# Opening chain in two token halves, with fewer warm-up products

**Profiler page.** How to read it: one execution, slowest core, us unless ns; L and a number is a source line. 1 busy time by engine, 2 the same in 40 slices (tenths; PEclk the granted TensorE clock), 3 DMA queues, 4 the chain that set the end, 5 groups by cost and what they waited for, 6 DMA issues and landing times.

```text
span 219.4 us, 3943 instructions; the slowest of 8 cores (217.1 to 219.4 us)
## 1 busy us (share of the span) xinstructions
PE 203.7 (93%) x1396; PEld 177.7 (81%) x1396; DVE 167.5 (76%) x320; ACT 163.6 (75%) x324; POOL 131.7 (60%) x113
## 2 busy tenths in 40 slices
PE   7999998999896699999999999999799996889994
PEld 6799897999784487867889999899797764658893
DVE  2557899975698999399889865879579999986203
ACT  2488666999989989759463899678999996684310
POOL 2118477899636107497969998732891058425591
PEclk9999999999999789999999999999999999999999
DMA  4898799946189425989923613489916847000001
GB/s 119 258 334 169 177 253 301 299 186 247 42 175 312 114 46 142 269 186 324 329 84 96 224 66 96 111 228 329 330 40 209 210 167 248 7 0 0 3 0 48
DMA packets 13315, 37.17 MB, mean 169 GB/s; under 512 B 1328, under 2 KB 2672, under 8 KB 12528
## 3 DMA queue, kind: packets, MB, share of 16 engines
q1 hardware_dynamic: 13296, 36.93, 56.9%
HBM read 36.59 MB, written 0.33 MB: 168 GB/s over the span
## 4 chain that ended last, share of the span: by engine, by line
PE 42%; ACT 21%; DVE 20%; DMA 8%; issue 4%; SPq 3%; POOL 0%; DVEq 0%; ACTq 0%
PE pf L661 11%; PE ph L161 9%; DMA wraw<-w_xz 8%; PE po L612 7%; PE pxy L161 5%; DVE xt L927 4%; DVE dec L943 4%; PE pz L161 4%; PE pxy L599 4%; ACT dec L802 4%; ACT L821 3%; ACT dec L804 3%; ACT h L821 2%; DVE pxy L964 2%; DVE xf L1003 2%
## 5 line engine op out<-in xcount | busy, mean ns | idle before, releaser
L451 POOL TENSOR_TENSOR wlo<-wraw,whi 128x512 fp32r<-128x512 f32 x32 | 42.6, 1353 | 15.5 <-DVE whi L918 15.5
L661 PE MATMUL pf<-w2raw,h 128*128 128x256 f32 x192 | 44.2, 382 | 0.7 <-ACT h L821 0.7
L927 DVE SCALAR_TENSOR_TENSOR xt<-pxy,par,xt 128x255 f32<-128x255 f32 (+2 forms) x96 | 38.7, 469 | 4.1 <-ACT xt L771 4.1
L661 PEld LDWEIGHTS pf<-w2raw,h 128*128 128x128 f32 x192 | 35.5, 190 | 6.2 <-ACT h L821 1.5
L802 ACT ACTIVATE dec<-srow,tokpar 128x256 f32<-128x256 f32 x64 | 31.8, 496 | 9.4 <-DVE dec L957 9.3
L457 POOL TENSOR_TENSOR w1lo<-w1raw,w1hi 128x1024 fp32r<-128x1024 f32 x10 | 24.2, 2416 | 18.8 <-DVE w1hi L924 18.8
L612 PE MATMUL po<-oraw,yg 128*128 128x256 f32 x128 | 31.3, 387 | 2.3 <-DVE yg L973 2.1
L943 DVE TENSOR_TENSOR dec<-dec,pz 128x768 f32<-128x768 f32 x32 | 29.6, 947 | 2.8 <-ACT dec L804 2.8
L612 PEld LDWEIGHTS po<-oraw,yg 128*128 128x128 f32 x128 | 23.2, 189 | 7.0 <-DVE yg L973 3.7
L599 PE MATMUL pxy<-dec,xtok 128*64 128x256 f32 (+1 forms) x256 | 25.3, 337 | 3.1 <-DVE dec L943 3.0
L821 ACT ACTIVATE h<-ph,par 128x256 f32<-128x256 f32 x48 | 19.9, 475 | 9.2 <-PE ph L161 8.1
(11 more groups left out here) (123 smaller groups left out, 473.7 us busy)
## 6 DMA issues: line engine op xcount, KB each, us to landing
wraw<-w_xz SPq DMA_DIRECT2D x16, 512.0 KB, 8.8
srow<-cs_rows SPq DMA_DIRECT2D x16, 512.0 KB, 6.4
w2raw<-w SPq DMA_DIRECT2D x6, 1024.0 KB, 11.6
w1raw<-w SPq DMA_DIRECT2D x10, 512.0 KB, 7.6
oraw<-w_out SPq DMA_DIRECT2D x16, 257.0 KB, 7.5
lrow<-ln_rows SPq DMA_DIRECT2D x5, 384.0 KB, 7.1
w1raw<-w SPq DMA_DIRECT2D x3, 256.0 KB, 6.2
dec<-w_bcdt SPq DMA_DIRECT2D x1, 384.0 KB, 7.8
```

Source lines behind the costliest of these rows:

```text
L451: pool.tensor_tensor(wlo[:, q % 2, part], wraw[:, q % 3, part], whi[:, q % 2, part].bitcast(F32), ALU.subtract).then_inc(w_split, 1)
L661: last = pe.matmul(pf[:, t * DM:(t + 1) * DM], h[:, j, t * P:(t + 1) * P], w2raw[:, l % 2, j, :], start=(j == t == 0), stop=(j == KH - 1), ...
L927: return dve.scalar_tensor_tensor(dst[:, k:TOK], src[:, 0:TOK - k], par[:, p0 + TAPS - 1 - k:p0 + TAPS - k], dst[:, k:TOK], ALU.mult, ALU.add)
```

**Timings so far.**

| | before |
|---|---|
| median of 3 runs | 221.17 us (221.14 to 221.49) |
| profiled execution, time | 221.15 us |
| profiled execution, span of its slowest core (core 3) | 219.4 us |
| spans of the 8 cores | 217.1 to 219.4 us |
| granted clock, core 3 | 0.992 |
| TensorE busy | 203.7 us (93%) |
| VectorE busy | 167.5 us (76%) |
| ScalarE busy | 163.6 us (75%) |
| GpSimd busy | 131.7 us (60%) |

**Task.**

```python
xn = layernorm(x)                      # no gain, no bias
z, xbc, dt = split(xn @ W_in)          # 4096, 4096 + 2*128, 64 columns
xbc = silu(causal_conv1d(xbc, 4 taps)) # x, B, C
dt = softplus(dt + dt_bias)
y = ssd(x, dt, A, B, C) + D * x        # 64 heads of 64, state 128
attn = rmsnorm(y * silu(z)) * norm_w @ W_out
m = xn
for i in range(6):                     # W1: 256 -> 1024, W2: 1024 -> 256
    m = gelu(m @ W1[i].T + b1[i]) @ W2[i].T + b2[i] + m
    if i < 5: m = layernorm(m) * g[i] + b[i]
out = x + attn + m
```

**Patch.** The statistics, the power, the normalised rows, the transposes, `xhi` and `xlo` are made for each half of the tokens (128) with semaphores counted by half, and the transposes of the two halves go to two PSUM banks. `WARM` goes from 7 to 5, `FILL` from 3 products of 256 columns to 1 of 128. TensorE's first products wait for `xhi` alone, and for `xlo` ahead of the second group of products. VectorE instead of ScalarE makes the high part of the first w1 piece, between the two halves of `xlo`.

```diff
--- before.py
+++ after.py
@@ -39,8 +39,8 @@
 EPS = 1e-5
 TINY = 1.2e-38
 NEVER = 1e30
-WARM = 7
-FILL = 3
+WARM = 5
+FILL = 1
 
 GROUP = 8
 ORDER = [(kind, g * GROUP + i) for g in range(NQ // GROUP) for kind in "AB" for i in range(GROUP)]
@@ -315,7 +315,7 @@
         rms_done = sem("rms_done")
 
         w1_open_in = [sem(f"w1_open_in{i}") for i in range(5)]
-        w1_open_hi = sem("w1_open_hi")
+        w1_open_hi = [sem(f"w1_open_hi{i}") for i in range(5)]
         w1_open_lo = sem("w1_open_lo")
         w1_hi_done = [sem(f"w1_hi_done{i}") for i in range(2)]
         w1_split = [sem(f"w1_split{i}") for i in range(2)]
@@ -502,8 +502,10 @@
             pool.memset(sqacc[:], 0.0).then_inc(sqacc_set, 1)
             pool.wait_ge(mhalf_set, 1)
             pool.wait_ge(eps_set, 1)
-            pool.wait_ge(vare_done, 1)
-            pool.tensor_tensor(rstd[:], vare[:], mhalf[:], ALU.pow).then_inc(rstd_done, 1)
+            for t in range(T):
+                pool.wait_ge(vare_done, t + 1)
+                pool.tensor_tensor(rstd[:, t:t + 1], vare[:, t:t + 1], mhalf[:, t:t + 1],
+                                   ALU.pow).then_inc(rstd_done, 1)
             for q in range(2):
                 for m in range(2):
                     w_lo(q, m)
@@ -631,16 +633,18 @@
                     tiles = [j for j in duo[i] if part.start <= j < part.stop]
                     if not tiles:
                         continue
-                    pe.wait_ge(w1_open_hi, n + 1)
+                    pe.wait_ge(w1_open_hi[n], 1)
                     if duo[i][0] >= 4:
                         pe.wait_ge(gelu_done, duo[i][0] - 2)
-                    for j in tiles:
-                        dst = ph[j % 4 // 2][:, j % 2 * TOK:(j % 2 + 1) * TOK]
-                        for k in range(KD):
-                            pe.matmul(dst, w1hi[:, j, k], xhi[:, k, :], start=(k == 0 and j == tiles[0]), stop=False,
-                                      skip_group_check=True)
-                            pe.matmul(dst, w1hi[:, j, k], xlo[:, k, :], start=False, stop=False,
-                                      skip_group_check=True)
+                    for x in (xhi, xlo):
+                        if n == 0 and x is xlo:
+                            pe.wait_ge(xlo_done, T)
+                        for j in tiles:
+                            dst = ph[j % 4 // 2][:, j % 2 * TOK:(j % 2 + 1) * TOK]
+                            for k in range(KD):
+                                pe.matmul(dst, w1hi[:, j, k], x[:, k, :],
+                                          start=(x is xhi and k == 0 and j == tiles[0]), stop=False,
+                                          skip_group_check=True)
                     pe.wait_ge(w1_open_lo, n + 1)
                     for j in tiles:
                         dst = ph[j % 4 // 2][:, j % 2 * TOK:(j % 2 + 1) * TOK]
@@ -677,15 +681,14 @@
             for _ in range(WARM):
                 pe.matmul(pf[:, 0:TOK], ones[:, 0:P], ones[:], start=True, stop=True)
             pe.wait_ge(ident_in, 16)
-            pe.wait_ge(xn_done, T)
-            for k in range(KD):
-                for t in range(T):
-                    last = pe.transpose(pxy[0][:, k * TOK + t * P:k * TOK + (t + 1) * P],
-                                        xn[:, t, k * P:(k + 1) * P], ident)
-            last.then_inc(xt_done, 1)
+            for t in range(T):
+                pe.wait_ge(xn_done, t + 1)
+                for k in range(KD):
+                    last = pe.transpose(pxy[t][:, k * P:(k + 1) * P], xn[:, t, k * P:(k + 1) * P], ident)
+                last.then_inc(xt_done, 1)
             for _ in range(FILL):
-                pe.matmul(pf[:, 0:TOK], ones[:, 0:P], ones[:], start=True, stop=True)
-            pe.wait_ge(xlo_done, 1)
+                pe.matmul(pf[:, 0:P], ones[:, 0:P], ones[:, 0:P], start=True, stop=True)
+            pe.wait_ge(xhi_done, T)
             for i in range(4):
                 open_first(i)
             pe.wait_ge(bc_split, 1)
@@ -829,14 +832,16 @@
 
             act.wait_ge(tiny_set, 1)
             act.activation(rms[:, 0:1], tiny[:], ACT.Gelu).then_inc(gelu_loaded, 1)
-            act.wait_ge(xt_done, 1)
-            act.copy(xhi[:].rearrange("p k t -> p (k t)"), pxy[0][:]).then_inc(xhi_done, 1)
+            xt_rows = [pxy[t][:, 0:DM].rearrange("p (k t) -> p k t", k=KD) for t in range(T)]
+            for t in range(T):
+                ts = slice(t * P, (t + 1) * P)
+                act.wait_ge(xt_done, t + 1)
+                act.copy(xhi[:, :, ts], xt_rows[t]).then_inc(xhi_done, 1)
 
             def opening_hi(i):
                 act.wait_ge(w1_open_in[i], 16)
-                act.copy(w1hi[:, opening[i]], w1raw[:, opening[i]]).then_inc(w1_open_hi, 1)
-
-            opening_hi(0)
+                act.copy(w1hi[:, opening[i]], w1raw[:, opening[i]]).then_inc(w1_open_hi[i], 1)
+
             opening_hi(1)
             opening_hi(2)
             opening_hi(3)
@@ -1013,17 +1018,26 @@
             for t in range(T):
                 dve.wait_ge(stats_done, t + 1)
                 dve.bn_aggr(mv[:, t, :], stats[:, t, :]).then_inc(mv_done, 1)
-            dve.wait_ge(mv_done, T)
-            dve.tensor_scalar(vare[:], mv[:, :, 1], EPS, None, ALU.add).then_inc(vare_done, 1)
-            dve.wait_ge(rstd_done, 1)
+                dve.wait_ge(mv_done, t + 1)
+                dve.tensor_scalar(vare[:, t:t + 1], mv[:, t, 1:2], EPS, None, ALU.add).then_inc(vare_done, 1)
             for t in range(T):
+                dve.wait_ge(rstd_done, t + 1)
                 dve.tensor_scalar(xn[:, t, :], hid[:, t, :], mv[:, t, 0:1], rstd[:, t:t + 1],
                                   ALU.subtract, ALU.mult).then_inc(xn_done, 1)
-            dve.wait_ge(xhi_done, 1)
-            dve.tensor_tensor(xlo[:].rearrange("p k t -> p (k t)"), pxy[0][:],
-                              xhi[:].rearrange("p k t -> p (k t)").bitcast(F32), ALU.subtract).then_inc(xlo_done, 1)
+            xt_rows = [pxy[t][:, 0:DM].rearrange("p (k t) -> p k t", k=KD) for t in range(T)]
+
+            def open_lo(t):
+                ts = slice(t * P, (t + 1) * P)
+                dve.wait_ge(xhi_done, t + 1)
+                dve.tensor_tensor(xlo[:, :, ts], xt_rows[t], xhi[:, :, ts].bitcast(F32),
+                                  ALU.subtract).then_inc(xlo_done, 1)
+
+            open_lo(0)
+            dve.wait_ge(w1_open_in[0], 16)
+            dve.tensor_copy(w1hi[:, opening[0]], w1raw[:, opening[0]]).then_inc(w1_open_hi[0], 1)
+            open_lo(1)
             for i, m in enumerate(opening):
-                dve.wait_ge(w1_open_hi, i + 1)
+                dve.wait_ge(w1_open_hi[i], 1)
                 dve.tensor_tensor(w1lo[:, m], w1raw[:, m], w1hi[:, m].bitcast(F32),
                                   ALU.subtract).then_inc(w1_open_lo, 1)
             dve.wait_ge(bc_hi_done, 1)
```

**Effect.** The kernel needs nearly the same time, 0.4% less.

| | before | after |
|---|---|---|
| median of 8 runs of each | 221.22 us | 220.57 us |
| ratio after / before | | 0.996, 95% interval 0.9943 to 0.9978 |
| profiled execution, time | 221.15 us | 219.69 us |
| span of its slowest core | 219.4 us (core 3) | 217.9 us (core 7) |
| spans of the 8 cores | 217.1 to 219.4 us | 215.7 to 217.9 us |

The account below looks back on a forecast made before the run. The prediction took a chain of single pieces of work to bound the opening, then the third weight block's transfer. Of 0.9 us won at the first product, 0 to 0.3 us would remain: 221.0 us, range 220.2 to 222.3.

Parts of the forecast that it names:

- The start of the first product: Opening: TensorE's first product was put near 8.2 us, 0.9 us earlier than its 9.10 us before.
- The parts: Opening: GpSimd's two powers 0.70 us each at most, half copy 0.3 us instead of 0.59, no wait for low part.
- What is left after the B/C weights: After ScalarE and VectorE convert the B and C weights, an estimated 0.3 us of the gain is left.
- the first tile's queue on VectorE: Low parts and first weight difference queue behind the new cast on VectorE; the first tile gains about 0.5 us.
- The step that failed: Third weight block: its transfer lands at 25.41 us regardless, so 0.3 us won earlier only lengthens VectorE's 0.43 us idle time.
- The other side, TensorE's clock: Opening products: five warm-ups may delay the clock's rise by microseconds, giving about 222.3 us; chance of slower by over 0.2%: 0.28.
- The likeliest case: Whole kernel: the gain stays hidden and the time is within 0.2% of before; chance 0.37.
- The forecast's sum: Whole kernel: a gain of 0 to 0.3 us in all.

**Why the prediction was right in direction and too small.**

**The cause of the measured gain.** The new order of the opening (the layer norm, the transposes and the high part made for half the tokens at a time, first products that wait for `xhi` alone, the first w1 piece's high part on VectorE) with fewer filler products starts the first product 1.06 us earlier after the first statistics (3.98 us for 5.04, medians of 8 cores). 0.67 us of this is won ahead of the first transposes (2.35 us for 3.02) and 0.39 us between them and the first product (1.62 us for 2.02); what the smaller copy, the dropped wait for `xlo` and the moved cast each bring of the second part was not measured apart. With `WARM` and `FILL` put back to 7 and 3 and the new order kept, the first product came 4.20 us after the statistics, so the order carries most of the gain; with `WARM` and `FILL` cut and the old order kept, it came after 5.00 us, so the cut alone carries none. Of the 1.06 us, 0.74 us is left at the first B/C product (`po<-xhi,bc_hi`, 10.27 us after the statistics for 11.01). From there to the first transposes of the MLP (`ph<-cst,u`) it passes undiminished, because the path is TensorE's unbroken row of products: that interval is 19.36 us before and 19.29 after. With two filler products put into this row it grew to 20.1 to 20.2 us on five cores whose clock was full over this row, about by the 0.87 us that the fillers take; with 0.61 us of extra work on VectorE ahead of the third weight block's cast it stayed at 19.24 and 19.54 us (19.22 to 19.52 on the cores of after). Both were read on intervals; what the two delays do to the time of the whole kernel is not shown.

**The start of the first product** was forecast as about 0.9 us earlier, near 8.2 us. Right: 8.06 us on the profiled core, 7.84 us in the median. The parts were right too: two powers of GpSimd end at about 6.36 us (6.16 before), the copies of the two halves take 0.83 us together for 0.59 but the first starts at 6.88 us for 7.74, and the low part is off the path to the first product.

**What is left after the B/C weights** of the 0.9 us was estimated as 0.3 us; it is 0.74 us, 0.88 us if times are counted from the start of the span. This term of the forecast was less than half its size. I had charged the first tile's queue on VectorE and then the conversion of the B/C weights in full. But those conversions stand behind the first layer's work in ScalarE's and VectorE's queues and came earlier with it. What does take something back is transfers: on core 6 of after, ScalarE stood still for 1.24 and 0.62 us before two pieces of w1, and TensorE for 0.38 us:

```profile
8.85 0.62 ACT L843 CAST w1hi<-w1raw 128x512 fp32r<-128x512 f32 x1 [1.24 <-DMA w1raw<-w]
10.09 0.62 ACT L843 CAST w1hi<-w1raw 128x512 fp32r<-128x512 f32 x1 [0.62 <-DMA w1raw<-w]
```

```profile
11.59 0.71 PE L645 MATMUL ph<-xhi,w1hi 128*128 128x256 f32 x4 [0.38 <-ACT h L824]
```

On cores where the pieces came in time, the interval from first product to B/C product was 5.89 us; the median is 6.23.

**The step that failed** is the claim that the path goes from a transfer at 25.41 us over VectorE's cast of the third weight block, so that anything won ahead of it only lengthens its idle time. It failed twice over. First, of the 8 cores of before only the profiled one waited for that transfer (0.43 us); on the other seven the cast followed VectorE's previous instruction, a scan, without a wait (0.72 or 0.73 us from start to start). And on those seven the next link was TensorE already: the cast of the fourth block waited 0.53 to 0.72 us for block 1's z projection, as on core 6 of before:

```profile
30.21 0.69 DVE L918 CAST whi<-wraw 128x1024 fp32r<-128x1024 f32 x1 [0.71 <-PE pz L161]
```

Second, even on the profiled core the cast of the third block did not set the pace. The lines that show it were in the trace of before, VectorE first and then TensorE:

```profile
29.72 0.30 DVE L989 BATCH_NORM_AGGREGATE mv<-stats 128x2 f32<-128x6 f32 x2
30.14 0.71 DVE L918 CAST whi<-wraw 128x1024 fp32r<-128x1024 f32 x1
```

```profile
26.78 0.47 PE L161 MATMUL pxy<-xhi,whi 128*128 128x256 f32 x1
...
29.72 0.28 PE L161 MATMUL pz<-xhi,wlo 128*128 128x256 f32 x1
```

The cast at 30.14 us needs block 1's z projection, whose products read the buffer that it writes (`whi` has two buffers; block 1 is the second weight block, since they are numbered from 0) and whose last product starts at 29.72 and ends at about 30.0, and VectorE is done with its statistics at 30.02. The two paths came in nearly together, with a gap of about 0.1 us that is printed as no wait, and the chain of waits followed VectorE's. After, on the profiled core, the tie is broken towards TensorE: 0.91 us of idle time, by TensorE, in the same place. The cast of the fourth block starts 3.35 to 3.37 us after TensorE's first product of block 1 on all 16 profiled cores of before and after.

**The other side, TensorE's clock.** The rival to the forecast was that, with fewer filler products, the clock rises only after the first products, and the kernel takes about 222.3 us. The mechanism is real. With five warm-up products and the halves, one core of 8 in the profile of after (core 3) had its first nine product starts or so 0.21 us apart, and its first B/C product came at 15.34 us where the others had 13.8 to 14.5:

```profile
8.53 0.77 PE L645 MATMUL ph<-xhi,w1hi 128*128 128x256 f32 x2 [0.33 <-DVE w1hi L1037]
9.10 0.63 PE L645 MATMUL ph<-xlo,w1hi 128*128 128x256 f32 x2
...
10.80 0.43 PE L652 MATMUL ph<-xhi,w1lo 128*128 128x256 f32 x2
11.07 0.63 PE L645 MATMUL ph<-xhi,w1hi 128*128 128x256 f32 x4
```

Over all profiled kernels that join the halves with five warm-up products (the kernel after and both delays, each delay twice), 7 or more products were so spaced on 6 of 40 cores; with seven warm-up products, on none of 16; with five and no halves, on 5 of 8 (15 products or more), where the stretch from the first product to the first B/C product grew by 1.5 to 2.4 us. The halves start TensorE's work earlier and so shorten the idle stretches that the cut opens; that this is why fewer cores were hit is argued, not tested by itself. So the late rise that was priced at 222.3 us was the fate of single cores and not of the kernel. What the cut is worth also differs by core: with the new order and seven warm-up products the first product came 4.16 to 4.23 us after the statistics on five cores, 0.2 us later than the 3.98 us with five, but 4.83 to 5.31 us on the three whose warm-up products ran long and held the transposes.

**The time:** 221.0 us with a range of 220.2 to 222.3 was given, 220.57 us came. The likeliest case was a change within 0.2%, and it did not come. The forecast's sum, a gain of 0 to 0.3 us, should have been 0.74 to 0.9 us; 0.65 us was measured. That 221.0 us lies so near is in part luck: the whole gain is small, and a forecast that hid it behind a wait could not be far off. What the slowest core gets depends also on a stretch of 3.4 us near 75 us in which the clock of some cores is at 1.2 GHz; core 7 of after has it (the columns are us, busy time and count by engine, the clock granted, the transfers' share and GB/s):

```profile
73.90:77.30 3.40, 3.40 (x19) 3.07 (x16) 3.37 (x6) 2.63 (x8) 0.00 (x0) 0.50 0.24 76
```

It and core 3 with its late clock are among the three slowest of the 8 (217.9 and 217.8 us), while the best three, at 215.7 to 215.9 us, had neither. But core 4, at 217.8 us, had neither either, so the two do not account for the spread of the cores, and the rest stays open.

**What to carry to other kernels.**

Before you say that a saving hides behind a wait, look at that wait on every core, and ask which of two paths would win if both moved: a link whose alternative arrives 0.1 us earlier binds nothing, and the chain of waits shows only one of the two. Here the profiled core was the one of 8 that waited for the transfer; the other seven showed the wait for TensorE. Where one engine's work stands without a gap from the change to the next join, a saving ahead of it can arrive there in full, as it did here, and the test is cheap: put idle work of known length into each of the two paths, in turn, and run the changed kernel with them. When filler products are cut, count on how many cores the clock then rises late.

**What the runs showed of the hardware that was not expected.**

Whether TensorE's clock is at its upper level for the first products after five warm-up products is decided core by core. Without the token halves the same instructions gave products 0.12 us apart (2.4 GHz) on three cores and 0.21 us apart (1.2 GHz) for 15 products or more on five. The length of the idle stretch ahead of the transposes does not decide it by itself: on the five it was 0.81 to 2.04 us, on the three 0.86, 1.31 and 1.71 us. On one of the five, core 3 with its 2.04 us, the clock had risen in the warm-up and fell back. The Trainium skill, "TensorE: Matmul & The Clock Gate", section "Wait — 56ns, not 53.3ns?", puts the distance of back-to-back starts at N / 1.2 GHz at the lower level and at N / 2.4 GHz + 2.5 ns at the upper; for 256 columns that is, as an estimate, 213 and 109 ns. The trace agrees at the lower level with 0.21 us; at the upper it has 0.12 us, and there the measurement decides. The column of the granted clock reads 1.00 up to the first record of a core, also while its products are 0.21 us apart (core 4 of the same run, whose first record is at 13.76 us), so the distance of the starts is what tells the level there.

The same seven warm-up products end between 6.2 and 7.5 us by their modelled ends, according to when the clock rises. On the cores of before where they ran long (to 7.39 us and beyond) the transposes had to wait for them: three of 8 had 5.4 to 5.7 us from statistics to first product, the others 5.0 to 5.1.
